# Graph attention passes: a turn's work in another order on VectorE and TensorE, and one matmul per step for the destination terms

**Trace summary.** How to read it: one execution, slowest core, us unless ns; L and a number is a source line. 1 busy time by engine, 2 the same in 40 slices (tenths; PEclk the granted TensorE clock), 3 DMA queues, 4 the chain that set the end, 5 groups by cost and what they waited for, 6 DMA issues and landing times. The chain is left out here.

```text
span 5679.4 us, 88159 instructions
## 1 busy us (share of the span) xinstructions
PE 4108.8 (72%) x20488; PEld 3085.1 (54%) x20488; DVE 3623.6 (64%) x10915; ACT 1374.3 (24%) x4355; POOL 3544.0 (62%) x3698
## 2 busy tenths in 40 slices
PE   1588888888769888888398666666667566666667
PEld 0466666666557776666345545444445444444445
DVE  5577777777756777776586665555553455555556
ACT  0144444444323333333131000000003000000004
POOL 1177666666167777777331377777772777777762
PEclk9876666666866777777598887878887777787779
DMA  1344444444244444444301533333332333333332
GB/s 45 105 129 124 121 120 122 122 122 121 75 116 129 130 128 131 129 129 130 112 0 48 156 105 105 105 105 105 105 105 68 110 104 104 105 105 105 104 91 94
DMA packets 292790, 605.64 MB, mean 107 GB/s; under 512 B 73991, under 2 KB 150549, under 8 KB 292582
## 3 DMA queue, kind: packets, MB, share of 16 engines
q0 software_dynamic: 169600, 466.20, 29.7%
q1 hardware_dynamic: 105846, 121.87, 7.2%
q10 hardware_dynamic: 17136, 15.63, 0.8%
HBM read 556.75 MB, written 46.67 MB: 106 GB/s over the span
## 5 line engine op out<-in xcount | busy, mean ns | idle before, releaser
L945 POOL DMA_INDIRECT work<-rows_gat,idx_ring x1760 | 1709.3, 971 | 896.2 <-issue 499.1
L1834 POOL DMA_INDIRECT work<-rows_gin,gin_idx x1764 | 1675.9, 950 | 797.3 <-issue 786.0
L1952 PE MATMUL psum<-work,hot 128*128 128x257 f32 (+1 forms) x3528 | 1259.6, 520 | 805.5 <-DMA work<-rows_gin,gin_idx 385.0
L1952 PEld LDWEIGHTS psum<-work,hot 128*128 128x128 f32 x3528 | 882.1, 265 | 1150.9 <-issue 567.1
L1893 DVE SCALAR_TENSOR_TENSOR arena<-arena,step_same,psum 128x257 f32 (+1 forms) x1764 | 848.9, 481 | 954.8 <-PE psum L1952 743.5
L1166 PE MATMUL psum<-arena,hot 128*128 128x258 f32 (+1 forms) x3520 | 1342.4, 546 | 41.7 <-ACT arena L1225 40.0
L1021 DVE SCALAR_TENSOR_TENSOR arena<-arena,psum 128x129 f32 (+1 forms) x2640 | 955.9, 388 | 215.0 <-PE psum L1166 134.8
L1166 PEld LDWEIGHTS psum<-arena,hot 128*128 128x128 f32 x3520 | 907.4, 272 | 284.2 <-ACT arena L1225 100.4
L1225 ACT ACTIVATE arena<-work,arena 128x129 f32<-128x129 f32 (+1 forms) x2640 | 891.5, 425 | 11.1
L1152 PEld LDWEIGHTS psum<-arena,hot 128*128 128x128 f32 x3520 | 491.0, 216 | 20.5 <-issue 1.0
L1152 PE MATMUL psum<-arena,hot 128*128 128x2 f32 (+1 forms) x3520 | 462.7, 262 | 0.8 <-DVE arena L989 0.8
(11 more groups left out here) (304 smaller groups left out, 3649.5 us busy)
## 6 DMA issues: line engine op xcount, KB each, us to landing
arena<-dl_rows SPq DMA_DIRECT2D x220, 256.0 KB
work<-rows_gin,gin_idx POOLq DMA_INDIRECT x1764, 2.8
work<-rows_gat,idx_ring POOLq DMA_INDIRECT x1760
rows_gat<-work SPq DMA_DIRECT2D x49, 130.0 KB, 1.9
rows_gat<-work SPq DMA_DIRECT2D x49, 129.0 KB, 2.1
rows_gin<-arena ACTq DMA_DIRECT2D x49, 128.5 KB, 3.5
x_rows<-arena ACTq DMA_DIRECT2D x49, 128.0 KB, 2.3
work<-x_rows SPq DMA_DIRECT2D x49, 128.0 KB, 3.5
```

The costliest lines, as they stand in the source:

```text
L945: nc.gpsimd.indirect_dma_start(ring[:, c, j], None, table, bass.IndirectOffsetOnAxis(ap=idx_ring[:, c, j:j + 1], axis=0)).then_inc(rows_in ...
L1834: nc.gpsimd.indirect_dma_start(ring[:, c, j], None, table, bass.IndirectOffsetOnAxis(ap=idx_ring[:, c, j:j + 1], axis=0)).then_inc(rows_in ...
L1952: nc.tensor.matmul(sums(j), pick[:, c % 2, j], ring[:, c, j], start=True, stop=True)\
```

**Timings so far.**

- median of 3 runs: 5700.06 us (5683.89 to 5711.97)
- profiled execution, its time: 5681.27 us
- its span: 5679.4 us
- PE / PEld busy: 4108.8 us (72%) / 3085.1 us (54%)
- DVE / ACT / POOL busy: 3623.6 us (64%) / 1374.3 us (24%) / 3544.0 us (62%)
- L1166 PE, the sums, x3520: 1342.4 us, 546 ns each
- L1021 DVE, the adds, x2640: 955.9 us, 388 ns each
- L1152 PE, `spread_ends`, x3520: 462.7 us, 262 ns each
- L1191 PE, `at_edge`, x5280: 171.5 us, 165 ns each
- L972 DVE, `select`, x220: 268.7 us, 1222 ns each

**Computes.**

```python
e = el[src] + er[dst]
e = jnp.where(e > 0, e, NEG_SLOPE * e)
m = jax.ops.segment_max(e, dst, num_segments=num_nodes)
ex = jnp.exp(e - m[dst])
s = jax.ops.segment_sum(ex, dst, num_segments=num_nodes)
alpha = ex / s[dst]
msg = z[src] * alpha[:, :, None]
out = jax.ops.segment_sum(msg, dst, num_segments=num_nodes)
```

**Modification.** On VectorE a turn lists `pick_t` ahead of `slope` and the scans, `select` only after the running maximum's second part, and the adds start after that; the places of the adds are read after the scans. On TensorE `flip_tops` follows `flip_el` directly; two sums stand ahead of the `at_edge` matmuls, four between them and `spread_ends`, and two behind it. The three bf16 parts of a step go through one matmul, as columns beside each other, where three accumulated before; a new reduction on VectorE adds the three parts. The sums use three PSUM banks in place of four.

```diff
-    sum_banks = (3, 5, 6, 7)
-    first = 5 - heads
+    sum_banks = (5, 6, 7)
...
@@ VectorE, slot
-                if new:
-                    select(s + 1, (c + 1) % RING, turn(t, c, -1, RING))
-                load_places()
+                if in_range(s, 0, NG):
+                    dve.wait_ge(dl_in[c % 2], (t * (RING // 2) + c // 2 + 1) * 16)
+                    ge(dve, edge_done, s - 1)
+                    nc.vector.tensor_scalar(pick_t[:, c % 2].rearrange("p j e -> p (j e)"), dl_ring[:, c % 2],
+                                            core.part[:, 0:1], None, ALU.is_equal).then_inc(dl_free, 1)
...
                 if in_range(s, 0, NG):
                     run_tops(s, c, t)
-                    dve.wait_ge(dl_in[c % 2], (t * (RING // 2) + c // 2 + 1) * 16)
-                    ge(dve, edge_done, s - 1)
-                    nc.vector.tensor_scalar(pick_t[:, c % 2].rearrange("p j e -> p (j e)"), dl_ring[:, c % 2],
-                                            core.part[:, 0:1], None, ALU.is_equal).then_inc(dl_free, 1)
...
-                add(0)
+                load_places()
+                if mid:
+                    dve.wait_ge(run_set, s * heads)
+                    nc.vector.tensor_copy(part[0], now).then_inc(part_set, 1)
                 if in_range(s, 0, NG):
                     set_ends(s)
                 if mid:
-                    dve.wait_ge(run_set, s * heads)
-                    nc.vector.tensor_copy(part[0], now).then_inc(part_set, 1)
-                if mid:
                     dve.wait_ge(part_set, s)
                     nc.vector.tensor_tensor(part[1], now, part[0], ALU.subtract).then_inc(max_set, 1)
-                add(1)
+                if new:
+                    select(s + 1, (c + 1) % RING, turn(t, c, -1, RING))
...
-                add(2)
+                add(0)
...
-                add(3)
+                    dve.wait_ge(edge_done, s)
+                    nc.vector.tensor_reduce(at_edge, edge_parts.rearrange("p j i n -> p j n i"), AX.X, ALU.add)\
+                        .then_inc(edge_whole, 1)
+                add(1)
...
-                add(7)
+                for j in range(5, GS):
+                    add(j)
@@ TensorE, slot
-                if old:
-                    for j in range(first):
-                        sum_step(j)
                 if in_range(s, 0, NG):
                     flip_tops(s)
+                if old:
+                    for j in range(2):
+                        sum_step(j)
                 if mid:
...
                     for j in range(GS):
-                        for i in range(3):
-                            last = nc.tensor.matmul(at_edge[:, j], pick_t[:, (c + 1) % 2, j],
-                                                    known[:, (c + 1) % 2, i, j], start=(i == 0), stop=(i == 2))
+                        last = nc.tensor.matmul(edge_parts[:, j], pick_t[:, (c + 1) % 2, j], known[:, (c + 1) % 2, :, j],
+                                                start=True, stop=True)
                     last.then_inc(edge_done, 1)
                 if old:
-                    for j in range(first, GS):
+                    for j in range(2, 6):
                         sum_step(j)
                 if in_range(s, 0, NG):
                     spread_ends(s, c)
+                if old:
+                    for j in range(6, GS):
+                        sum_step(j)
```

More of the change, by code:

```diff
@@ L882, in edge_pass @@
         dl_ring = take(GS * P).bitcast(BF16).rearrange("p (r n) -> p r n", r=2)
-        edge = take(9 * G4).rearrange("p (n j h) -> p n j h", n=9, j=GS)
+        edge = take(11 * G4).rearrange("p (n j h) -> p n j h", n=11, j=GS)
         reset_ring = take(2 * heads * P)[0:GS].rearrange("p (r n) -> p r n", r=2)
@@ L891, in edge_pass @@
         lifted, slope, drop_a, drop, term, term_s, gap, gap_c, weight = (edge[:, n] for n in range(9))
+        at_edge = edge[:, 9:11].rearrange("p a j h -> p (a j h)").rearrange("p (j n) -> p j n", j=GS)
         assert low <= AGG0
@@ L898, in edge_pass @@
     top = core.bank(2, G4).rearrange("p (j h) -> p j h", j=GS)
-    at_edge = core.bank(4, GS * 2 * heads).rearrange("p (j n) -> p j n", j=GS)
-    iota_ps = core.bank(4)[:, 2 * P:3 * P]
-    sum_banks = (3, 5, 6, 7)
-    first = 5 - heads
+    edge_parts = core.bank(4, GS * 6 * heads).rearrange("p (j i n) -> p j i n", j=GS, i=3)
+    iota_ps = core.bank(3, P)
+    sum_banks = (5, 6, 7)
     def sums(j):
@@ L919, in edge_pass @@
                  "weight_set scale_set dl_free weighted_set lifted_set slope_set run_set part_set kept_set drop_set "
-                 "fall_set term_set score_set edge_read").split()
+                 "fall_set term_set score_set edge_read edge_whole").split()
         (idx_set, pick_set, el_flipped, tops_run, tops_flipped, ends_set, top_done, max_set, edge_done, gap_set,
          weight_set, scale_set, dl_free, weighted_set, lifted_set, slope_set, run_set, part_set, kept_set,
-         drop_set, fall_set, term_set, score_set, edge_read) = sems(
+         drop_set, fall_set, term_set, score_set, edge_read, edge_whole) = sems(
             nc, st, " ".join(f"{name}_{x}" for x in names))
@@ L1094, in slot @@
                                             kept_max[:, r, :, 1:GS + 1], ALU.subtract).then_inc(fall_set, 1)
-                    dve.wait_ge(edge_done, s)
+                    dve.wait_ge(edge_whole, s)
                     nc.vector.tensor_tensor(term, ring[:, (c - 1) % RING, :, el0:el0 + heads],
                                             at_edge[:, :, 0:heads], ALU.add).then_inc(term_set, 1)
-                add(4)
+                add(2)
                 if mid:
@@ L1103, in slot @@
                         .then_inc(score_set, 1)
-                add(5)
+                add(3)
                 if mid:
@@ L1108, in slot @@
                         .then_inc(edge_read, 1)
-                add(6)
+                add(4)
                 if mid:
@@ L1186, in slot @@
                     pe.wait_ge(dl_free, s)
-                    ge(pe, edge_read, s - 1)
+                    ge(pe, edge_whole, s - 1)
                     for j in range(GS):
-                        for i in range(3):
-                            last = nc.tensor.matmul(at_edge[:, j], pick_t[:, (c + 1) % 2, j],
-                                                    known[:, (c + 1) % 2, i, j], start=(i == 0), stop=(i == 2))
+                        last = nc.tensor.matmul(edge_parts[:, j], pick_t[:, (c + 1) % 2, j], known[:, (c + 1) % 2, :, j],
+                                                start=True, stop=True)
                     last.then_inc(edge_done, 1)
                 if old:
-                    for j in range(first, GS):
+                    for j in range(2, 6):
                         sum_step(j)
```

**Predicted.** A VectorE-TensorE loop was taken to bound the first pass, gathers the second. Its fall from 10.6 to 10.2 us, 0.3 to 0.4 us per turn over 110 turns, gave some 35 us: 5667 us, range 5590 to 5755.

**Effect.** The edit cost 0.57% of the run time.

The changed kernel takes 5725.45 us (median of 12 runs, 5719.16 to 5736.27), the kernel before 5693.29 us (12 runs, 5680.10 to 5711.97). The ratio is 1.0057, with a 95% interval of 1.0045 to 1.0068: 32 us slower. The profiled execution of the changed kernel has a span of 5718.8 us.

A forecast was written before the change was run, and what follows sets the result against it.

The forecast's parts named there:

- the rest up to the mean turn of 11.04 us: First pass: the part of the 11.04 us turn beyond the 10.6 us VectorE-TensorE loop, placed between turns and left unchanged.
- The loop without a jump: First pass, VectorE to TensorE and back: about 10.6 us per turn before, 10.2 after, saving 0.3 to 0.4 us per turn.
- The loop that closes: First pass: sums 6 and 7 behind the spread, add 7 before the next scans; eight sums at 0.65 us, 10.2 us altogether.
- The second pass: Already at the gather floor, 10.23 us per turn of 8 against about 10.0; no gain expected.
- The way to the other side: First pass: clock low through eight sums, 0.75 us or more each, 0.5 us more per turn, 5755 us; slower-by-over-0.5% chance 0.27.
- 16 saved matmuls: First-pass loop on TensorE, between the maximum's parts and the spread: 16 fewer small matmuls save about 0.5 us per turn.
- the new reduction: On VectorE, adding the three parts: put at 0.2 us per turn of added cost.

**Why the prediction was wrong.**

Forecast were 5667 us, some 35 us (0.6%) faster; measured were 5725.45 us, 32 us slower (ratio 1.0057, 1.0045 to 1.0068).

**The main cause.** VectorE runs a pass as a loop of four turns, each of 8 steps of 128 edges. In the first pass it stands still after each jump back to the head of that loop, 2.8 to 2.9 us at once (55.9 us in 20 jumps before, 57.3 after) and more ahead of the scan. The kernel before hid part of that: VectorE reached the jump while TensorE was in the spread (the matmuls of `spread_ends`), TensorE had three sums to do meanwhile, and `select`, 1.23 us of VectorE's own work, covered most of the second piece. The changed order puts sums 6 and 7, the last of a turn's eight, behind the spread, so VectorE, which adds them up, reaches the jump only when TensorE is through; and it puts the scan and `flip_tops`, TensorE's transpose of its result, in front of all sums and of `select`. TensorE's wait for the scan grew from 41.8 to 262.5 us in 900 us. The turn with the jump went from 12.39 to 13.07 us, the next from 11.24 to 12.50. Three runs show it. With VectorE's first pass written out without a jump in both kernels, the changed order took 5591.83 us and the old 5608.19: the loss is gone. In both of these GpSimd gathers without a pause over 0.5 us, so the order no longer sets the time, and the 16 us are no proof that the new one is better. With only sums 6 and 7 put back ahead of the spread, stalls and all, the changed kernel took 5674.9 us, 51 us less, more than the whole loss; of the 1.76 us gained per four turns, 1.09 lie in the two turns at the jump and 0.67 in the other two. What the other two covers, the three sums and `select`, are worth by themselves was not measured.

**The step that failed** was the one that set the rest up to the mean turn of 11.04 us aside, as time that lies between turns and that "the change leaves". The first piece of the stall the change left; what it cost did not stay, because its cost depends on what the order lets run beside it: four turns grew from 44.37 to 46.16 us, all of it in the two turns at the jump (0.68 and 1.26 us). The profile before had the stall in plain sight: 55.9 us of idle time on VectorE at one line, 20 times, with no releaser, in turns of 12.39 us among turns of 10.3. The sum should have been made over the four turns of a round of the loop, the jump among them.

**The loop without a jump**, from VectorE to TensorE and back, was forecast to fall from 10.6 to 10.2 us, by the eight sums that now lie on it. The two turns that touch no jump took 10.47 and 10.12 us, 10.30 in the mean, so its new length was about right; but the old one was 10.37 us (10.29 and 10.45), not 10.6, which left 0.07 us per turn for the change (20.59 for 20.74 us a pair) instead of 0.3 to 0.4. Written out without a jump the changed order took 10.24 us per turn, but there the gathers alone fill the time.

**The loop that closes** through sums 6 and 7 was named, and VectorE does wait for them, about 1.6 us in each turn where no jump disturbs it (138.6 us in 89 waits). It was priced as a length alone. A second price was missed: in the changed kernel no turn of the steady first pass is under 10.0 us, while with the two sums ahead of the spread turns of 9.15 us appear behind a stall and make up part of it.

**The second pass** was forecast to gain nothing, as its gathers already filled the time. It made 704 gathers in 900 us in both kernels and gained nothing: right. In the profiled execution it took 8 us more (1129.9 for 1121.8 us); why stays open, as the same second pass took 1121.8 and 1136.2 us in two executions.

**The way to the other side** was a clock that stays low through all eight sums. The sign came out that way, but not so: the granted clock in the first pass rose from 0.69 to 0.78 of full while the pass got slower. It is low behind the jump, 0.63 while TensorE does the sums of that turn (817.16 to 826.00), but it was low there before too (0.60 in 839.00 to 850.30). The single matmul per step and the new reduction are not shown to be any of the loss: alone in the kernel before, where the forecast had 16 saved matmuls at about 0.5 us and the reduction at 0.2 us per turn, they took 15 us off (5680.35 us, ratio 0.9973, 0.9962 to 0.9985), 0.14 us per turn if all of it lies in the first pass.

**What to carry to other kernels.**

When a loop's body has a mean time above that of its plain turns, split the turns by their place in the loop before summing a path; idle time with no releaser at the first line behind a jump is a cost that work on other engines may be hiding. Before reordering, ask of each engine's list what is left for the others to do when this one stops at its jump, and keep long operations and other engines' spare work there. Work that an engine must await at the very end of its turn can take away its lead, and so its power to make up a stall, as sums 6 and 7 did here.

**What the hardware showed unexpectedly.**

In the first pass VectorE stands still for about 2.8 us behind each jump to the head of its loop. The stall goes with transfers of the queue that the profile calls "instruction". DMA queues of the kernel before, 400 to 1300 us (packets, MB, share of 16 engines):

```profile
q14 instruction: 100, 0.82, 0.3%
```

and 1700 to 2600 us, in the second pass, whose VectorE turns hold half as many adds:

```profile
q14 instruction: 1, 0.01, 0.0%
```

About five packets, of 8.2 KB each, go with each round of four turns in the first pass, and none in the second, where VectorE's first line behind the jump shows no such idle time. They also fit in time. In the profiled execution of the changed kernel, at the jump whose stall ends at 813.99 us, one packet falls in 811.80 to 812.60:

```profile
q14 instruction: 1, 0.01, 3.9%
```

and the next in 814.00 to 815.00, ahead of the second piece at the scan. So it is at each of the 20 jumps of 400 to 1300 us, in both kernels: one such packet inside the stall, 2.0 to 2.3 us before VectorE goes on, and one 0.3 to 0.7 us after that. With the first pass written out on VectorE 44 packets remain in the same 900 us of the kernel before, and no stall: there code that runs straight on was loaded in time. The Trainium skill, in Runtime: NRT & Kernel Launch, section Instruction fetch mechanics, says that a taken branch to code outside what the engine holds forces a fetch before it can go on, and names it as a reason to unroll. The trace agrees: the idle time of 2.8 us came once per jump, and went when the jump went. A round of the loop has 140 VectorE instructions with work in the first pass and 104 in the second, in the kernel before; that the second is spared because its loop is small enough to be held was not tried.

Removing the jump was worth more than any order here: written out without it, the first pass of the kernel before took 88 us off 5696 (ratio 0.9842, 0.9813 to 0.9871), and that of the changed kernel 134 us off 5725.
